# Gated delta-rule attention with a routed FFN on eight cores: state products of the own tiles and transition products of tiles 0 to 2 on VectorE, with a new order on every engine

## What was changed

The multiplication of `m_terms` for tiles 0, 1 and 2, and both parts of that of `o_terms` for tiles 4 to 7, are issued by VectorE and no longer by GpSimd, with the same shapes and operands. The 8 DMAs of each `sp_send` and `sp_send_m` are two groups of 4, and other DMAs may stand between the groups. Semaphores are split by the engine that makes a product. Every engine has a new order: nearly all lines of `PLAN` change, of which some are shown. The functions for sums on VectorE and sends on ScalarE are there, but their lists of tiles are empty, and no fill step is in the plan.

```diff
+S_PARTS = 2
...
-    "act_gates": [10.42],
-    "act_h1": [17.12, 22.96, 27.61, 32.64, 38.66, 45.06, 57.13, 64.51],
-    "dve_fb": [22.72, 27.92, 33.21, 38.62, 45.17, 56.77, 71.98, 81.6],
-    "dve_gates": [11.15, 11.48, 11.94, 17.6, 17.82],
-    "dve_mod": [8.93, 11.82],
-    "dve_stat": [12.34, 12.58, 12.82, 13.06, 14.02, 15.83, 17.12, 17.36],
-    "dve_zero": [0.86],
-    "dve_o": [116.28, 119.85, 137.92, 143.63, 153.28, 160.01, 172.22, 179.29],
-    "pe_front": [16.93, 23.47, 27.73, 34.11, 40.14, 47.97, 61.82, 67.25],
-    "pe_late": [20.98, 25.46, 30.58, 36.6, 42.15, 52.79, 58.97, 65.01],
-    "pe_wo": [126.29, 151.1, 174.38, 197.1],
-    "pool_m": [42.79, 51.34, 66.36, 77.81, 90.92, 110.57, 126.86, 152.96],
-    "pool_ones": [5.08],
-    "pool_s": [114.42, 119.59, 135.09, 140.06, 146.38, 158.38, 166.32, 172.21],
-    "pool_u": [46.3, 54.26, 69.72, 84.53, 98.53, 117, 132.5, 155.55],
-    "sp_send": [36.47, 42.24, 53.52, 64.72, 79.4, 101.17, 106.58, 144.6],
-    "sp_send_m": [48.48, 59.68, 74.34, 88.16, 95.97, 120.77, 125.83, 149.66],
...
+    "act_gates": [11.48],
+    "act_h1": [9.5, 14.4, 17.85, 23.64, 30.12, 35.6, 48.46, 56.18],
+    "dve_fb": [16.3, 22.52, 22.84, 30.89, 45.83, 46.68, 69.59, 74.74],
+    "dve_gates": [16.89, 17.09, 17.42, 90.14, 103.44],
+    "dve_m": [36.64, 42.53, 56.63],
+    "dve_stat": [4.79, 4.99, 5.19, 5.39, 9.59, 12.99, 13.45, 13.8],
+    "dve_start": [9.79],
+    "dve_zero": [9.8],
+    "dve_o": [100.44, 102.3, 121.33, 124.45, 144.26, 145.4, 156.06, 166.63],
+    "dve_s": [99.43, 101.58, 118.73, 123.73, 143.05, 143.66, 155.34, 165.91],
+    "pe_front": [10.85, 16.29, 19.02, 24.72, 33.25, 39.97, 52.06, 64.42],
+    "pe_late": [9.99, 14.9, 18.34, 27.59, 30.62, 36.37, 48.96, 57.64],
+    "pe_wo": [107.31, 130.19, 151.58, 173.11],
+    "pool_m": [66.26, 76.48, 94.77, 114.47, 133.65],
+    "pool_ones": [93.71],
+    "pool_u": [37.22, 44.75, 57.07, 69.41, 83.64, 103.17, 117.44, 136.5],
+    "sp_send": [29.61, 32.17, 35.44, 38, 46.87, 51.99, 57.11, 59.67, 67.35, 69.91, 87.15, 89.71, 107.33, 109.89, 126.51, 129.07],
+    "sp_send_m": [40.67, 43.23, 49.43, 54.55, 62.23, 64.79, 72.47, 75.03, 82.03, 84.59, 102.21, 104.77, 119.98, 122.54, 140.2, 142.76],
...
-PARTS = {"dve_move": C, "dve_add": C, "dve_mix": 7, "act_mix": 7, "dve_copy": O_PARTS, "pool_s": O_PARTS, "dve_o": O_PARTS,
+PARTS = {"dve_move": C, "dve_add": C, "dve_mix": 7, "act_mix": 7, "dve_copy": O_PARTS, "pool_s": O_PARTS, "dve_s": O_PARTS,
+         "sp_send": S_PARTS, "act_send": S_PARTS, "sp_send_m": S_PARTS, "act_send_m": S_PARTS, "dve_o": O_PARTS,
          "dve_lnvar": 2, "dve_lnrec": 2, "act_ln1": 2, "dve_mod": 2, "dve_modp": 2, "dve_gates": 5, "dve_scores1": 2, "dve_rank1": 2, "dve_rank2": 2,
          "pe_hidden": EXPERTS + 1, "act_silu": EXPERTS + 1, "pe_down": EXPERTS + 1, "dve_expert": EXPERTS + 1}
+
+
+ON_DVE = {"m": (0, 1, 2), "u": (), "s": (4, 5, 6, 7), "msum": (), "usum": ()}
+BY_ACT = {"send": (), "send_m": ()}
+ELSEWHERE = {"pool_m": "m", "pool_u": "u", "pool_s": "s", "pe_m": "msum", "act_m": "msum", "pe_u": "usum", "act_u": "usum"}
+
+
+def others(what):
+    return tuple(t for t in range(PRE if what == "s" else 0, TILES) if t not in ON_DVE[what])
+
+
+def units(name, count):
+    engine, what = name.split("_", 1)
+    parts = PARTS.get(name, 1)
+    if what in BY_ACT:
+        return [(t, p) for t in range(TILES) for p in range(parts) if ((t, p) in BY_ACT[what]) == (engine == "act")]
+    if name in ELSEWHERE:
+        tiles = others(ELSEWHERE[name])
+    elif engine == "dve" and what in ON_DVE:
+        tiles = ON_DVE[what]
+    elif what == "fill":
+        tiles = range(count)
+    else:
+        tiles = range(TILES - count // parts, TILES)
+    return [(t, p) for t in tiles for p in range(parts)]
...
+        def wait_ready(eng, what, t):
+            if t in ON_DVE[what + "sum"]:
+                eng.wait_ge(ev(f"{what}_ready_dve"), ON_DVE[what + "sum"].index(t) + 1)
+            else:
+                eng.wait_ge(ev(f"{what}_ready_act"), others(what + "sum").index(t) + 1)
+
+        def terms_free(eng, what, t):
+            if t > 0 and t - 1 in ON_DVE[what + "sum"]:
+                eng.wait_ge(ev(f"{what}_ready_dve"), ON_DVE[what + "sum"].index(t - 1) + 1)
+            elif t > 0:
+                eng.wait_ge(ev(f"{what}_summed"), others(what + "sum").index(t - 1) + 1)
+
+        def made(what, t):
+            return ev(f"{what}_on_dve" if t in ON_DVE[what] else f"{what}_on_pool")
+
+        def wait_made(eng, what, t, part=0):
+            if t < (PRE if what == "s" else 0):
+                return
+            same = ON_DVE[what] if t in ON_DVE[what] else others(what)
+            eng.wait_ge(made(what, t), same.index(t) * (O_PARTS if what == "s" else 1) + part + 1)
...
+        def rows_of(part):
+            return range(part * K // S_PARTS, (part + 1) * K // S_PARTS)
+
+        def send_kq(eng, t, part):
+            eng.wait_ge(ev("kq_new2"), t + 1)
+            wait_made(eng, "m", t - 2)
+            wait_made(eng, "u", t - 2)
+            for row in rows_of(part):
+                eng.dma_start(ops[t % 2][row:128:K, :, :], send[t % SENDS][:, Q0:Q0 + 2 * N]).then_inc(ev(f"sent{t % 2}"), 16)
+
+        def send_m(eng, t, part):
+            wait_ready(eng, "m", t)
+            wait(eng, "p_new2", own(t) + 1)
+            wait(eng, "moved", (t - 1) * C)
+            wait_made(eng, "s", t - 2, O_PARTS - 1)
+            some = slice(0 if is_own(t) else N, 2 * N)
+            for row in rows_of(part):
+                eng.dma_start(moves[t % 2][row:128:K, :, some], send[t % SENDS][:, P0 + some.start:P0 + some.stop])\
+                    .then_inc(ev(f"m_sent{t % 2}"), 16)
+
+        def m_product(eng, t):
+            terms_free(eng, "m", t)
+            eng.wait_ge(ev(f"sent{t % 2}"), 16 * K * (t // 2 + 1))
+            eng.wait_ge(ev("b_dec2"), t + 1)
+            pushed = bc(region(t, B0).rearrange("p (c l o) -> p l c o", l=L, o=1), [128, L, C, K])
+            pulled = ops[t % 2][:, :, 0:N].rearrange("p k (c l) -> p l c k", l=L)
+            eng.tensor_tensor(m_terms[:, 0:L, :].rearrange("p l (c k) -> p l c k", k=K), pushed, pulled, ALU.mult).then_inc(made("m", t), 1)
+
+        def u_product(eng, t):
+            terms_free(eng, "u", t)
+            eng.wait_ge(ev(f"sent{t % 2}"), 16 * K * (t // 2 + 1))
+            eng.wait_ge(ev("v_ready"), t + 1)
+            vals = bc(v[:, span(t)].rearrange("p (c l o) -> p l c o", l=L, o=1), [128, L, C, K])
+            keys = ops[t % 2][:, :, N:2 * N].rearrange("p k (c l) -> p l c k", l=L)
+            eng.tensor_tensor(u_terms[:, :, :].rearrange("p l (c k) -> p l c k", k=K), vals, keys, ALU.mult).then_inc(made("u", t), 1)
+
+        def s_product(eng, t, part):
+            some = slice(part * C // O_PARTS, (part + 1) * C // O_PARTS)
+            eng.wait_ge(ev("state_copied"), own(t) * O_PARTS + part + 1)
+            eng.wait_ge(ev(f"m_sent{t % 2}"), 16 * K * (t // 2 + 1))
+            wait(eng, "o_ready", (own(t) - O_BUFS + 1) * O_PARTS)
+            st = state_own[:, own(t) * C:(own(t) + 1) * C, :].rearrange("p c (o k) -> p c o k", o=1)[:, some]
+            pulled = moves[t % 2][:, :, 0:N].rearrange("p k (c l) -> p c l k", l=L)[:, some]
+            eng.tensor_tensor(o_terms[own(t) % O_BUFS][:, some, :, L:], bc(st, [128, C // O_PARTS, L, K]), pulled, ALU.mult)\
+                .then_inc(made("s", t), 1)
...
                 if step == "sp_send":
-
-                    sp.wait_ge(ev("kq_new2"), t + 1)
-                    wait(sp, "m_mul", t - 1)
-                    wait(sp, "u_mul", t - 1)
-                    for row in range(K):
-                        sp.dma_start(ops[t % 2][row:128:K, :, :], send[t % SENDS][:, Q0:Q0 + 2 * N]).then_inc(ev(f"sent{t % 2}"), 16)
+                    send_kq(sp, t, part)
...
                 if step == "sp_send_m":
-                    sp.wait_ge(ev("m_ready"), t + 1)
-                    wait(sp, "p_new2", own(t) + 1)
-                    wait(sp, "moved", (t - 1) * C)
-                    wait(sp, "s_terms", (own(t) - 1) * O_PARTS)
-                    some = slice(0 if is_own(t) else N, 2 * N)
-                    for row in range(K):
-                        sp.dma_start(moves[t % 2][row:128:K, :, some], send[t % SENDS][:, P0 + some.start:P0 + some.stop])\
-                            .then_inc(ev(f"m_sent{t % 2}"), 16)
+                    send_m(sp, t, part)
...
                 if step == "pool_m":
-
-                    wait(pool, "m_summed", t)
-                    pool.wait_ge(ev(f"sent{t % 2}"), 16 * K * (t // 2 + 1))
-                    pool.wait_ge(ev("b_dec2"), t + 1)
-                    pushed = bc(region(t, B0).rearrange("p (c l o) -> p l c o", l=L, o=1), [128, L, C, K])
-                    pulled = ops[t % 2][:, :, 0:N].rearrange("p k (c l) -> p l c k", l=L)
-                    pool.tensor_tensor(m_terms[:, 0:L, :].rearrange("p l (c k) -> p l c k", k=K), pushed, pulled, ALU.mult).then_inc(ev("m_mul"), 1)
```

(186 more changed lines are left out.)

127 lines of the change are left out of this document (15 added, 112 removed), and 100 rows, old and new, of the table PLAN.

## The computation

```python
def step(S, ins):                      # 1024 steps, 4 sequences, 16 heads of 8
    r_t, w_t, k_t, v_t, a_t, b_t = ins
    Sa = jnp.einsum('bhvk,bhk->bhv', S, a_t)
    S = S * jnp.exp(w_t)[:, :, None, :] + Sa[..., None] * b_t[:, :, None, :] + v_t[..., None] * k_t[:, :, None, :]
    o = jnp.einsum('bhvk,bhk->bhv', S, r_t)
    return (S, o)
...
h = _layernorm(x, axis=-1) * (1 + ca) + sa
x = x + ga * _L0_attn_ref(h, ...)      # 7 projections of shifted h, the scan, group norm, gate, W_o
h = _layernorm(x, axis=-1) * (1 + cb) + sb
x = x + gb * _L0_ffn_ref(h, ...)       # one shared and 8 routed experts (top 2), 128 -> 512 -> 128, all computed
return x
```

## Where the time went without the edit

| | us |
|---|---|
| median of 3 runs | 233.27 |
| lowest, highest run | 233.02, 237.4 |
| span of the profiled execution, slowest core | 230.4 |

### One profiled run, no edit

How to read it: one execution, slowest core, us unless ns; L and a number is a source line. 1 busy time by engine, 2 the same in 40 slices (tenths; PEclk the granted TensorE clock), 3 DMA queues, 4 the chain that set the end, 5 groups by cost and what they waited for, 6 DMA issues and landing times.

```text
span 230.4 us, 4524 instructions; the slowest of 8 cores (227.5 to 230.4 us)
## 1 busy us (share of the span) xinstructions
PE 185.5 (81%) x1276; PEld 163.6 (71%) x1276; DVE 144.4 (63%) x616; ACT 119.5 (52%) x319; POOL 124.3 (54%) x221
## 2 busy tenths in 40 slices
PE   1448988979999659586487579999998899988994
PEld 1337977779979537364174359899987898977993
DVE  5392046512796959769997799898649953341422
ACT  2455787735853451000001052699478876977561
POOL 6002268799699899799999997239102200000000
PEclk9999999979999977979859979999999999999999
DMA  5699501653540734517507501740520000000000
GB/s 144 146 320 278 222 0 43 178 152 91 137 118 25 193 80 119 133 49 202 141 10 201 158 0 39 201 130 0 137 61 0 3 0 13 3 0 11 4 0 11
DMA packets 21816, 21.62 MB, mean 94 GB/s; under 512 B 2720, under 2 KB 21152, under 8 KB 21536
## 3 DMA queue, kind: packets, MB, share of 16 engines
q1 hardware_dynamic: 21360, 20.94, 32.9%
q10 hardware_dynamic: 432, 0.39, 0.7%
HBM read 6.39 MB, written 0.26 MB: 29 GB/s over the span
## 4 chain that ended last, share of the span: by engine, by line
PE 27%; issue 9%; ACT 6%; DVE 6%; SPq 4%; POOL 3%; DMA 1%; ACTq 0%; POOLq 0%; DVEq 0%
PE bank L512 27%; ACT late L813 3%; SPq L494 2%; SPq L502 2%; DVE bank L1149 1%; DMA moves<-send 1%; DVE terms L1142 1%; ACT L813 1%; POOL u_terms L964 1%; DVE xn L1197 1%; POOL o_terms L972 1%; POOL terms_kq L930 1%; ACT late L790 1%; POOL mul L879 0%; DVE send L1122 0%
## 5 line engine op out<-in xcount | busy, mean ns | idle before, releaser
L813 ACT ACTIVATE late<-bank,vec 128x128 f32<-128x128 f32 x144 | 40.6, 374 | 11.4 <-PE bank L512 11.2
L512 PE MATMUL bank<-w,late 128*128 128x128 f32 x288 | 38.6, 279 | 1.8 <-ACT late L813 1.7
L512 PE MATMUL bank<-late,w 128*128 128x128 f32 x288 | 38.6, 281 | 1.3 <-DVE x_tok L1260 1.3
L512 PE MATMUL bank<-mul,ones_hd 128*128 128x128 f32 (+2 forms) x72 | 29.7, 501 | 10.5 <-POOL mul L879 8.2
L512 PEld LDWEIGHTS bank<-w,late 128*128 128x128 f32 x288 | 34.8, 192 | 3.0 <-ACT late L813 2.8
L512 PEld LDWEIGHTS bank<-late,w 128*128 128x128 f32 x288 | 35.4, 196 | 2.0 <-DVE x_tok L1260 1.8
L1142 DVE TENSOR_TENSOR terms<-bank,moves 128x64 f32<-128x64 f32 x128 | 28.1, 219 | 7.3 <-DMA moves<-send 4.8
L1149 DVE TENSOR_REDUCE bank<-terms 128x8 f32<-128x72 f32 x128 | 29.6, 231 | 3.0 <-DVE terms L1142 0.3
L972 POOL TENSOR_TENSOR o_terms<-state_own,moves 128x512 f32<-128x512 f32 x8 | 12.2, 1526 | 28.0 <-DVE state_own L1155 28.0
L512 PEld LDWEIGHTS bank<-m_terms,ident 128*128 128x128 f32 x144 | 21.1, 232 | 8.3 <-issue 8.3
L512 PE MATMUL bank<-m_terms,ident 128*128 128x128 f32 x144 | 21.9, 319 | 5.2 <-issue 4.1
(11 more groups left out here) (170 smaller groups left out, 325.8 us busy)
## 6 DMA issues: line engine op xcount, KB each, us to landing
ops<-send SPq DMA_DIRECT2D x64, 128.0 KB, 2.5
w<-in_w SPq DMA_DIRECT2D x2, 2304.0 KB, 14.6
moves<-send SPq DMA_DIRECT2D x32, 128.0 KB, 2.6
moves<-send SPq DMA_DIRECT2D x32, 64.0 KB, 2.1
x_tok<-in_x SPq DMA_DIRECT2D x2, 256.0 KB, 5.5
late<-in_w SPq DMA_DIRECT2D x2, 256.0 KB, 6.0
late<-in_wmod ACTq DMA_DIRECT2D x1, 256.0 KB, 5.2
out<-x_tok SPq DMA_DIRECT2D x4, 64.0 KB, 1.5
```

The source lines that it names most:

```text
L512: return pe.matmul(out, lhs_t, rhs, start=start, stop=stop)
L813: act.activation(hid[n_ % 2][:, m, :], ps_ffn[n_ % 3][:, m * N:(m + 1) * N], ACT.Silu, bias=vec[:, BE1 + part * HB + m:BE1 + part * HB + m ...
```

## Forecast, written ahead of the run

GpSimd limits tile preparation and scan to about 134 us, then TensorE the FFN. First FFN 4.5 + 11 + 5 - 1, about 19.5 us earlier, tail 1: span 230.4 to about 210, plus 2.9, about 212.5 us (206 to 222).

## On the chip

Change in run time: -4.5%.

| | us |
|---|---|
| changed kernel, median of 4 runs | 225.9 (222.1 to 227.0) |
| kernel before beside it, median of 4 runs | 233.8 |
| ratio, 95% interval | 0.9548 (0.9417 to 0.968) |
| span of the profiled execution, slowest core | 220.4 |
| forecast | 212.5 (206 to 222) |

A forecast was written before the change was run, and what follows sets the result against it.

The forecast's parts named there:

- the relief of GpSimd: Before the first FFN: three transition products and tile 4's state products leave GpSimd, taking about 11 us off it.
- 1 us off for crowding: Before the first FFN: 1 us subtracted from the forecast gain because the moved products crowd VectorE.
- VectorE's gaps: From 58 to 134 us: VectorE has 14.2 us to spare, into which about 5 us of moved products fit.
- my 8.4: Moved products on VectorE: 1.2 us per transition product and 0.6 us per state product, 8.4 us in all.
- all 20 us: Whole kernel: the change takes 3 x 2.61 and 8 x 1.53 = 20 us of products from GpSimd.
- The start: Kernel start: layer-norm statistics go first, so the first projections come 4 to 5 us earlier; 4.5 in the sum.
- hidden DMA issue: Chain before tile 4's FFN: about half of 10 us of DMA issue gets hidden, 5 us in the sum.
- The tail: From tile 4's FFN to the end, 94 us nearly filled by TensorE: at most a few us gained, 1 taken.
- The rival that I had named: VectorE carries scan and products, orders collide, the start's gain is eaten: about 236 us; no separate chance given.

## Afterwards

### Why the prediction was wrong on the size

**Main cause of the outcome.** The gain has two parts, a new order with an earlier start, and products moved to VectorE within that order. The mark used here is the last addition of the attention output to the residual, for tile 7, right ahead of the last FFN; all marks are medians over the eight cores of a profiled execution. By it the changed kernel is 10.9 us ahead (201.7 to 190.8 us). The new order with every product left on GpSimd was 4.8 us ahead (196.9), of which the earlier start makes about 3.1, since putting only the start back in the changed kernel cost 3.1. Moving the state products to VectorE gave 3.0 us more (193.9), and the transition products another 3.1. The sum of the last two is better shown than either, as two executions of the same instructions differed by up to 2.0 us at an earlier mark. Neither part stands alone as a recipe: the products moved in the old order made the kernel slower, 246.1 us against 234.5, although GpSimd was busy for 11.4 us less of the 76 us from 58 to 134 us.

**The step that failed.** I had put the relief of GpSimd at 11 us before the first FFN, with 1 us off for crowding, on the ground that the products fit into VectorE's gaps. With the order held fixed, the eleven products on VectorE brought the residual of tile 4, right ahead of the first FFN, forward by 4.2 us (121.7 to 117.5; 3.3 us by a second execution of the changed kernel): 1.8 us came with the state products and 2.4 with the transition products, where 3.1 and 7.8 us of GpSimd's work were taken away before that mark. This term was wrong by about 6 us. With the products VectorE, and no longer GpSimd, became the limit ahead of the first FFN: from 98 to 134 us VectorE was busy for 34.2 of 36 us in the changed kernel, for 30.2 before, and in the chain that ended last its share of the span rose from 6% to 11% while GpSimd's 3% went. Two readings of mine lie behind that:

- The products were sized from a dense reduce of as many elements (1.22 us), at 1.2 and 0.6 us. They took 2.19 and 1.06 us, 15.0 us in all against my 8.4, because they read their second operand with a step of 256 elements. With dense reads they took 1.27 and 0.73 us, the mark of tile 4 came 1.5 us earlier and that of tile 7 2.9 us. VectorE, which had 14.2 us to spare between 58 and 134 us, was left with 5.
- I counted all 20 us as taken from GpSimd. It lost only 11.5 us of busy time (124.3 to 112.8), so its other instructions took about 8.5 us more. The order is not the reason, as with all products on GpSimd in the new order it was busy for 124.4 us. VectorE's product with two SBUF inputs keeps GpSimd waiting: a GpSimd multiplication of 0.36 us took 2.20 us beside a product of 2.01. With the state read from PSUM, GpSimd's instructions beside the state products kept their length. The Trainium skill says this in "SBUF — State Buffer", section "Who interferes with whom": a VectorE instruction with two SBUF inputs contends with a GpSimd instruction that reads SBUF. The trace agrees. What this hold costs in time is not shown: taking it away for the state products alone did not make the kernel faster (227.2 us, ratio 0.9718).

Only the slow reads have a number at the mark of tile 4, 1.5 us of the 6, and it lies within what two executions can differ by. How the 6 us divide between the slow reads, the hold and the crowding of VectorE stays open.

**What held.** The start: 4.5 us forecast, 4.1 us at the first normalization of the scan's operands and 4.3 at the first move of the scan. The order of the rest: I gave 5 us to hidden DMA issue. The new order with its products on GpSimd brought the residual of tile 4 forward by 8.5 us (130.2 to 121.7); 3.4 of them are the start's, as its return cost 3.4 us at the first move, and 5.1 remain. In the chain that ended last, SyncE's DMA issue had 9.5 us before (slowest core of each kernel), 5.0 us in the new order with all products on GpSimd, and nothing in the changed kernel, which speaks for this reading. It was not isolated, though: GpSimd was also filled earlier, busy for 77.8 us of the 80 from 40 to 120 us, and for 74.5 before.

**The tail.** I expected it 1 us shorter; between the residuals of tiles 4 and 7 it grew from 71.5 to 73.3 us. TensorE was busy for 61.2 of the last 67 us, so there was little to gain. In the changed order two small router steps of tile 4 stand beside GpSimd's long products on all eight cores and take 1.8 and 2.5 us where 0.2 is usual, and TensorE waits 3.3 us behind them; the kernel before does not have this wait on any core. With one of the two steps writing to PSUM, and so free of GpSimd, 2.8 us of the wait were left and the last mark moved by 1.4 us, so how much of the growth is theirs stays open.

**The sum.** Forecast for the first FFN: 4.5 for the start, 11 - 1 for the products and 5 for hidden issue, 19.5 us. Measured at the residual of tile 4: 3.4 + 4.2 and a remainder of 5.1, 12.7 us, and 1.8 lost again in the tail. (The tail before is 96 us of the 230.4, not the 94 that I wrote; the sum does not use it.) The rival that I had named, products that crowd VectorE in an order that does not suit them, with 236 us, did not come about in the changed kernel. The old order with the products on VectorE, at 246.1 us, is such a case.

### What to carry to other kernels

Before an elementwise product moves from GpSimd to VectorE, price it by a row with the same access steps, not by the number of its elements; then ask whether it has two SBUF inputs, for in that case GpSimd gets back less than the product took there. In a statically ordered kernel, work moved without a new order can cost more than it frees, as it did here, so undo the order and the move separately before either is given the credit. A late mark taken as the median of all cores shows differences of 3 us and more; take a yardstick for it on the same chip, for an execution with the same instructions was off by up to 2 us here.

### What the runs showed of the hardware

- VectorE's fp32 product of 128x1024 took 1.27 us with dense reads and 2.19 us with one operand at a step of 1 KB; of 128x512 it took 0.73 and 1.06 us. The Trainium skill, "SBUF — State Buffer", section "Specifications (TRN2)", asks for at least two hits in a 16-byte line for full bandwidth; the slower strided reads here agree with that.
- With one of the two inputs in PSUM the strided product of 128x512 kept its time (1.04 for 1.06 us), but GpSimd was no longer held: its multiplications beside it took 0.64 and 0.35 us.
- The hold works the other way round too. Small steps of VectorE with one SBUF input and an SBUF output, of 0.2 us, took 1.86 and 2.53 us beside GpSimd's products of 2.65 us. With its output in PSUM one of them took 0.16 us; 7 in place of 8 elements changed nothing for the other (1.84 us). The Trainium skill, "SBUF — State Buffer", section "Who interferes with whom", lists casts and `tensor_scalar` among the operations that can take the port pair that VectorE shares with GpSimd, and the runs agree.
